# Scan stage of a two-layer kernel: the product with silu(z) taken from VectorE to ScalarE and GpSimd

## The chip, the cores and the metric

One core of one Trainium2 chip runs the whole program. The metric is device microseconds of one execution. Engines: PE is TensorE, DVE is VectorE, ACT is ScalarE, POOL is GpSimd, SP is SyncE.

## The reference

The input is (8, 1024, 48, 48) f32, L = 48 * 48 = 2304 positions. The first layer normalises it and cuts its 1024 channels into 16 groups of 64, which makes 8 * 16 = 128 independent sequences of 2304 steps. Each goes through a Mamba block:

```python
xz = jnp.einsum('bld,ed->ble', xc, in_proj_w)
xm, z = jnp.split(xz, 2, axis=-1)
...
h = dA * h + d_t[:, :, None] * B_t[:, None, :] * u_t[:, :, None]
y = jnp.einsum('bds,bs->bd', h, C_t)
...
y = ys.swapaxes(0, 1) + xconv * D_p
y = y * jax.nn.silu(z)
return jnp.einsum('bld,md->blm', y, out_proj_w)
```

d is 128 inner channels and s 16 states. A projection to 1024 channels follows, then the second layer, a gated group attention. Only the lines quoted concern the change.

## The kernel before, in words

Four stages follow one another: normalise, mamba (the scan stage, from about 950 to 15920 us of the span), project and gated_group. Only mamba is touched.

**Tiles.** A sequence is cut into CH = 3 chunks of LC = 768 positions (HB = 384 is half of one, what a PSUM bank takes). The 128 channels by 16 states of a chunk are 16 tiles of 128 partitions, which are the 16 scans of a chunk (DS = 16): four groups g of four tiles b. Partitions of a tile are 4 states by 32 channels. A step k is one scan; a sequence has STEPS = 48 steps.

**What one chunk does.** ACT makes the decay of a tile in psum_da (`decay`, L572), POOL the input terms of two tiles at a time in dbu (`input_terms`, L662), DVE scans a tile into h (`scan`, L766). Then h is multiplied by C: the tiles of group 0 by POOL (`times_c`, L670, two instructions), those of the groups 1 to 3 by DVE out of psum_c (L773, six instructions), which PE fills by a broadcast of a row of C (`c_row`, L409). PE adds the tiles up in psum_y (`y_add`, L426), on top of `diag` (L417), which starts psum_y with u times D. There is one psum_y. DVE's `gate` (L781) multiplies the finished y with silu(z) into z. PE's `out` (L434, L437) projects that chunk of z and adds the skip path into psum_w, ACT's `out` evacuates psum_w to ym (L579), and SP stores it.

**Beside it** stands the prelude of the next sequence. It fills psum_w, of which there is one too, piece by piece: u, z, bc and v (the step widths delta). The table USERS says at which step of a sequence which piece is filled; ACT evacuates it one step later (u L517, z L523, bc L534 to L541, softplus of v L547 to L551), DVE finishes delta (`finish_delta`, L752) two steps later, and POOL's `product` (du, L639) and `rest` and `low` (L646, L652) three and nine steps later. Each fill waits until the piece before has left psum_w.

**The order.** Every engine runs its queue in order, written out by hand as a loop over the steps st = 0 to 47 of a sequence p. The engines stand at different places of the stream at the same st:

```python
LEAD_SCAN = 8
LEAD_DA = LEAD_SCAN + DA_RING
LEAD_DBU = LEAD_SCAN + 2 * DBU_RING
USERS = {0: ("u", 0), 2: ("u", 1), 4: ("u", 2), 6: ("u", 3), 8: ("u", 4), 10: ("z", 0), 12: ("v", 0), 14: ("v", 1), 16: ("o", 0),
         18: ("z", 1), 20: ("bc", 0), 24: ("v", 2), 26: ("v", 3), 28: ("z", 2), 30: ("o", 1), 32: ("bc", 1), 34: ("z", 3),
         36: ("z", 4), 40: ("v", 4), 42: ("v", 5), 46: ("o", 2)}
```

DVE and PE work at scan st + 8, ACT makes the decay of st + 10 (DA_RING = 2 buffers: the decay of k waits until scan k - 2 is done), POOL the input terms of st + 14 (DBU_RING = 3 buffers of two: the terms of k and k + 1 wait until scan k - 5 is done). With r = (st + 8) % 16: the gate of DVE stands at r = 5 behind scan 5, `diag` of PE at r = 6, `out` of PE at st = 16, 30 and 46 (r = 8, 6 and 6), `out` of ACT one st later, behind the decay of that st. `out` is therefore in PE's queue ahead of the C row of r = 9, and in ACT's ahead of the decay for r = 12 in the first chunk and for r = 10 in the two others. POOL's own C products stand behind the input terms of k % 16 = 12 and 14.

Of the kernel before, what the change touches and what calls it, by code (L numbers as in the profile page):

```python
# [25 lines left out]
DS = 16  # L26
# [61 lines left out]
def mamba(nc, d, sequences):  # L88

    with ExitStack() as ctx:  # L90
# [62 lines left out]
        s_gate, s_of, s_oe = (sem(n) for n in ("gated_ready", "out_filled", "out_evacuated"))  # L153
# [197 lines left out]
        def _(pe):  # L351
# [59 lines left out]
            def diag(i, k):  # L411

                j, c, _, _ = where(k)
                pe.wait_ge(s_gate, i * CHUNKS + (k // DS + CREDIT))
                for a in range(2):
                    t = c * LC + a * HB
                    pe.matmul(psum_y[:, a, 0:HB], diag_d[:], u[j][:, t:t + HB], start=True, stop=False)  # L417
# [85 lines left out]
        def _(act):  # L503
            for s in (s_bcv, s_mid, s_da, s_carry, s_u, s_z, s_abs, s_exp, s_ln, s_silu_u, s_silu_z, s_oe):
                act.sem_inc(s, CREDIT)
# [6 lines left out]
            def evacuate_u(m, j, q):  # L512
                act.wait_ge(s_fill, m * len(FILLS) + nth(("u", q)))

                act.wait_ge(s_y, m * (CH * FOLDS) + (CREDIT - (CH + 1) * FOLDS + 1))
                s = wide(q)
                act.activation(u[j][:, s], psum_w[:, 0:s.stop - s.start], ACT.Identity, bias=conv_b[:]).then_inc(s_u, 1)  # L517
# [56 lines left out]

            def out(n, c):
# [27 lines left out]
            def body(i, last):  # L603
                for p in range(SEQS):
                    n, j = i * SEQS + p, p % 2
                    more = not (last and p == SEQS - 1)
                    for st in range(STEPS):
                        k = p * STEPS + st + LEAD_DA
                        if not (last and k >= BODY):
                            decay(i, k)  # L610
                        kind, e = USERS.get(st - 1, ("", 0))
# [16 lines left out]
        def _(pool):  # L628
            for s in (s_dbu, s_du, s_pmul, s_res, s_lo):
# [50 lines left out]

            product(0, 0, 0)
# [7 lines left out]
            def body(i, last):  # L689
                for p in range(SEQS):  # L690
                    n, j = i * SEQS + p, p % 2
                    for st in range(STEPS):
                        step(i, p * STEPS + st + LEAD_DBU, last)
                        if not (last and p == SEQS - 1):
# [12 lines left out]
        def _(dve):  # L707
# [3 lines left out]
            for s in (s_scan, s_mul, s_gate, s_delta):  # L711
# [64 lines left out]
            def gate(i, k):  # L776
                j, c, _, _ = where(k)
                dve.wait_ge(s_y, i * (CHUNKS * FOLDS) + (k // DS * FOLDS + FOLDS + CREDIT))
                dve.wait_ge(s_silu_z, i * SEQS + (k // STEPS + 1 + CREDIT))
                zc = halves(cut(z[j], c))  # L780
                dve.tensor_tensor(zc, zc, psum_y[:, :, 0:HB], ALU.mult).then_inc(s_gate, 1)  # L781

            def step(i, k, on):
# [7 lines left out]
                if r == 5 and not early:  # L791
                    gate(i, q0 - DS)
# [1305 lines left out]
```

## Time and profile before

| what | value |
|---|---|
| median of 3 runs | 20391.88 us (20390.27 to 20393.62) |
| the profiled execution | 20389.5 us, its span 20387.3 us |
| busy in the span | PE 75%, DVE 86%, ACT 56%, POOL 78% |
| scan stage | about 950 to 15920 us, DVE and POOL at nine tenths or more in all its slices |
| the gate, L781 | 384 instructions, 918 to 954 ns |

The profile is that of one execution. A busy share is an average over stages; the scan stage takes three quarters of the span. Rows of a timeline give the start, the length and the engine of an instruction, and in brackets how long the engine sat idle ahead of it and what released it. Instructions that follow one another on an engine overlap by some 0.05 to 0.1 us in these records, so starts are subtracted from starts.

### The profile page before, as it was taken

To read this page: it belongs to the slowest core of one execution; us is meant where nothing else is said; L and a number is where in the kernel's file an instruction comes from. 1 tells how busy PE (TensorE), PEld (TensorE's weight loads), DVE (VectorE), ACT (ScalarE), POOL (GpSimd) and SP (SyncE) were. 2 spreads that over 40 slices of the span, in tenths; PEclk is the share of its full clock that TensorE was granted. 3 is DMA by queue.
4 is the path that set the end of the run, shared out by engine and by line. 5 is a ranking of instruction groups with operands and counts; after the bars stand their busy time and mean duration, and the time that the engine had idled before them with its cause. 6 is when DMAs were issued, how large, how long until landed. Compare 5 with 4: busy or idle time off the path is not lost. (4 is left out here: it accounts for less than half of the span.)

```text
span 20387.3 us, 236366 instructions
## 1 busy us (share of the span) xinstructions
PE 15358.2 (75%) x59692; PEld 5858.8 (29%) x59692; DVE 17600.0 (86%) x14540; ACT 11469.0 (56%) x16181; POOL 15970.1 (78%) x5612
## 2 busy tenths in 40 slices
PE   6666777667777767677777777677777799989999
PEld 3211111111111111111111111111111455556666
DVE  5499999999999999999999999999999422258888
ACT  7666666666666666666666666666666211135555
POOL 4499999999999999999999999999999433324444
PEclk8766666666666666666666666666666899999999
DMA  5477777777777777777777777777777333323323
GB/s 208 148 177 175 179 177 175 179 177 174 179 177 175 179 177 175 179 177 175 178 177 178 177 174 179 178 174 179 177 174 178 116 112 111 111 83 117 110 110 112
DMA packets 1458824, 3295.80 MB, mean 162 GB/s; under 512 B 297201, under 2 KB 520196, under 8 KB 1430532
## 3 DMA queue, kind: packets, MB, share of 16 engines
q1 hardware_dynamic: 1457412, 3279.78, 62.3%
q8 instruction: 544, 8.91, 0.2%
q14 instruction: 868, 7.11, 0.1%
HBM read 2555.89 MB, written 700.71 MB: 160 GB/s over the span
## 5 line engine op out<-in xcount | busy, mean ns | idle before, releaser
L662 POOL TENSOR_TENSOR dbu<-du,bb 128x1536 f32<-128x1536 f32 x3072 | 10538.7, 3444 | 1022.9 <-DVE h L766 1002.6
L766 DVE TENSOR_TENSOR_SCAN h<-psum_da,dbu 128x768 f32<-128x768 f32 (+1 forms) x6144 | 10475.0, 1740 | 194.4 <-ACT psum_da L572 167.0
L572 ACT ACTIVATE psum_da<-delta,a_neg 128x768 f32<-128x768 f32 x6144 | 5516.7, 903 | 5006.9 <-DVE h L766 4954.3
L773 DVE TENSOR_TENSOR h<-h,psum_c 128x1536 f32<-128x1536 f32 x2304 | 3974.7, 1725 | 1.0 <-PE psum_c L409 1.0
L426 PE MATMUL psum_y<-h,fold 128*32 128x384 f32 x24576 | 3666.7, 708 | 1.3 <-DVE h L773 1.1
L409 PE MATMUL psum_c<-parts,pick 96*128 96x384 bf16 x2304 | 998.0, 433 | 3266.4 <-DVE h L773 3265.2
L670 POOL TENSOR_TENSOR h<-h,cb 128x1536 f32<-128x1536 f32 x768 | 2439.7, 3177 | 0.0
L1241 PE MATMUL proj_psum<-proj_y,proj_w 128*128 128x384 f32 x6144 | 1991.9, 487 | 17.2 <-ACT proj_y L1317 17.2
L409 PEld LDWEIGHTS psum_c<-parts,pick 96*128 96x128 bf16 x2304 | 233.1, 101 | 5565.6 <-DVE h L773 5471.7
L417 PE MATMUL psum_y<-u,diag_d 128*128 128x384 f32 x1536 | 1112.9, 879 | 531.3 <-DVE z L781 531.3
L1284 DVE SCALAR_TENSOR_TENSOR proj_xin<-proj_psum,proj_bias,proj_xin 128x768 f32<-128x768 f32 x192 | 195.3, 1017 | 1524.9 <-PE proj_psum L1241 1524.9
L1241 PEld LDWEIGHTS proj_psum<-proj_y,proj_w 128*128 128x128 f32 x6144 | 1168.6, 190 | 833.5 <-issue 20.8
L1346 POOL TENSOR_TENSOR proj_y<-proj_y,proj_rstd 128x768 f32<-128x768 f32 x192 | 340.8, 1817 | 1343.4 <-ACT proj_rstd L1314 1343.4
L386 PE MATMUL psum_w<-xs,w_z 64*128 64x512 f32 (+1 forms) x1280 | 1169.1, 1013 | 40.5 <-DVE delta L752 25.5
L393 PE MATMUL psum_w<-u,w_step 128*128 128x384 f32 x1536 | 1072.7, 794 | 0.0
L426 PEld LDWEIGHTS psum_y<-h,fold 128*32 128x32 f32 x24576 | 689.9, 134 | 1189.3 <-issue 1186.6
L1308 ACT ACTIVATE proj_sq<-proj_y 128x768 f32<-128x768 f32 x192 | 158.1, 841 | 1240.4 <-DVE proj_y L1263 871.4
L382 PE MATMUL psum_w<-xs,w_conv_a 128*128 128x512 f32 (+1 forms) x1280 | 746.1, 667 | 115.1 <-ACT ym L579 92.1
L417 PEld LDWEIGHTS psum_y<-u,diag_d 128*128 128x128 f32 x1536 | 446.9, 321 | 1276.0 <-DVE z L781 1045.3
L434 PE MATMUL psum_w<-z,w_out 128*64 128x384 f32 x1536 | 539.2, 797 | 337.1 <-DVE delta L752 336.0
L1989 POOL TENSOR_TENSOR gate_norm_in<-gate_rstd,gate_nb 128x1 f32<-128x1 f32 x64 | 12.1, 190 | 995.8 <-DVE gate_nb L1857 995.8
L639 POOL TENSOR_TENSOR du<-delta,u 128x768 f32<-128x768 f32 x384 | 696.7, 1814 | 69.5 <-DVE delta L752 69.5
(240 smaller groups left out, 19975.4 us busy)
## 6 DMA issues: line engine op xcount, KB each, us to landing
delta<-delta_spill SPq DMA_DIRECT2D x1536, 384.0 KB, 7.0
du<-delta_spill SPq DMA_DIRECT2D x1536, 384.0 KB, 12.5
bb<-bc_spill SPq DMA_DIRECT2D x6144, 96.0 KB, 2.5
delta_spill<-delta SPq DMA_DIRECT2D x384, 384.0 KB, 2.9
delta_spill<-du SPq DMA_DIRECT2D x384, 384.0 KB, 3.2
cb<-bc_spill SPq DMA_DIRECT2D x1536, 96.0 KB, 2.5
xs<-normed_input SPq DMA_DIRECT2D x640, 192.0 KB, 3.3
norm_x<-in_x SPq DMA_DIRECT2D x192, 384.0 KB, 6.2
```

The costliest lines, as they stand in the source:

```text
L382: pe.matmul(w, w_conv_a[:], xs[j][:, 3 + s.start:3 + s.stop], start=True, stop=False)
L386: pe.matmul(psum_w[:, 0:s.stop - s.start], w_z[:], xs[j][0:DM, 3 + s.start:3 + s.stop], start=True, stop=True).then_inc(s_fill, 1)
L393: pe.matmul(w, w_step[:], u[j][:, q * HB:(q + 1) * HB], start=False, stop=True).then_inc(s_fill, 1)
L409: pe.matmul(psum_c[:, 0:HB], pick[:, (g - 1) * P:g * P], parts[:, t:t + HB], start=True, stop=True).then_inc(s_c, 1)
L417: pe.matmul(psum_y[:, a, 0:HB], diag_d[:], u[j][:, t:t + HB], start=True, stop=False)
L426: ins = pe.matmul(psum_y[32 * b:32 * b + 32, a, 0:HB], fold[:], h[:, g * DB + b, a * HB:(a + 1) * HB], start=False, stop=(g == DB - 1), ti ...
L572: act.activation(psum_da[k % DA_RING][:, 1:LC + 1], delta4[k // DS % 2][:, b, :], ACT.Exp, scale=a_neg[:, g * DB + b:g * DB + b + 1]).then ...
L662: pool.tensor_tensor(dbu[k // 2 % DBU_RING][:, :, 1:LC + 1], du4[k // DS % 2][:, b:b + 2, :], spread(bb[g][:], 2, LC), ALU.mult).then_inc( ...
L670: pool.tensor_tensor(h[:, b:b + 2, 0:LC], h[:, b:b + 2, 1:LC + 1], spread(cb[:], 2, LC), ALU.mult).then_inc(s_pmul, 1)
L766: dve.tensor_tensor_scan(hk[:, t:LC + 1], psum_da[k % DA_RING][:, t:LC + 1], dbu[k // 2 % DBU_RING][:, k % 2, t:LC + 1], 0.0, ALU.mult, AL ...
L773: dve.tensor_tensor(h[:, g * DB:(g + 1) * DB, t:t + HB], h[:, g * DB:(g + 1) * DB, t + 1:t + 1 + HB], spread(psum_c[:, 0:HB], DB, HB), ALU ...
L1241: ins = pe.matmul(psum[q % 2][:, a, 0:HB], w[:, k, m * P:(m + 1) * P], y[e % TRIO][k][:, a * HB:(a + 1) * HB], start=(k == 0), stop=(k == ...
```

## The change

DVE's `gate` out of PSUM goes. In its place ACT copies psum_y to the chunk of u that `diag` and `product` have used up (`evacuate_y`, at r = 5, behind the decay of that step and ahead of the evacuation of the prelude's piece), and POOL multiplies that with silu(z) in SBUF (`gate`, at r = 6, behind the input terms and the C product of that step). `diag` now waits for ACT's copy; PE's `out` waits for POOL's product by the same semaphore as before, and ACT's u evacuations wait, in place of the last addition into psum_y, for the last gate of the sequence that had the same u buffer.

```diff
--- before.py
+++ after.py
@@ -150,7 +150,7 @@
         s_c, s_y = sem("c_broadcast"), sem("y_added")
         s_da, s_dbu, s_scan, s_carry = sem("da_ready"), sem("dbu_pairs_ready"), sem("scan_done"), sem("carry_copied")
         s_mul, s_pmul = sem("hc_by_vector"), sem("hc_by_pool")
-        s_gate, s_of, s_oe = (sem(n) for n in ("gated_ready", "out_filled", "out_evacuated"))
+        s_yc, s_gate, s_of, s_oe = (sem(n) for n in ("y_evacuated", "gated_ready", "out_filled", "out_evacuated"))
         s_st = sem("ym_stored")
 
         def halves(t):
@@ -411,7 +411,7 @@
             def diag(i, k):
 
                 j, c, _, _ = where(k)
-                pe.wait_ge(s_gate, i * CHUNKS + (k // DS + CREDIT))
+                pe.wait_ge(s_yc, i * CHUNKS + (k // DS + CREDIT))
                 for a in range(2):
                     t = c * LC + a * HB
                     pe.matmul(psum_y[:, a, 0:HB], diag_d[:], u[j][:, t:t + HB], start=True, stop=False)
@@ -501,7 +501,7 @@
 
         @block.scalar
         def _(act):
-            for s in (s_bcv, s_mid, s_da, s_carry, s_u, s_z, s_abs, s_exp, s_ln, s_silu_u, s_silu_z, s_oe):
+            for s in (s_bcv, s_mid, s_da, s_carry, s_u, s_z, s_abs, s_exp, s_ln, s_silu_u, s_silu_z, s_yc, s_oe):
                 act.sem_inc(s, CREDIT)
             act.sem_inc(s_st, 16)
             act.preload_act_table_set("natural_log_exp_and_others")
@@ -512,7 +512,7 @@
             def evacuate_u(m, j, q):
                 act.wait_ge(s_fill, m * len(FILLS) + nth(("u", q)))
 
-                act.wait_ge(s_y, m * (CH * FOLDS) + (CREDIT - (CH + 1) * FOLDS + 1))
+                act.wait_ge(s_gate, m * CH + (CREDIT - CH))
                 s = wide(q)
                 act.activation(u[j][:, s], psum_w[:, 0:s.stop - s.start], ACT.Identity, bias=conv_b[:]).then_inc(s_u, 1)
 
@@ -572,6 +572,12 @@
                 act.activation(psum_da[k % DA_RING][:, 1:LC + 1], delta4[k // DS % 2][:, b, :], ACT.Exp,
                                scale=a_neg[:, g * DB + b:g * DB + b + 1]).then_inc(s_da, 1)
 
+            def evacuate_y(i, k):
+
+                j, c, _, _ = where(k)
+                act.wait_ge(s_y, i * (CHUNKS * FOLDS) + (k // DS * FOLDS + FOLDS + CREDIT))
+                act.activation(halves(cut(u[j], c)), psum_y[:, :, 0:HB], ACT.Identity).then_inc(s_yc, 1)
+
             def out(n, c):
                 act.wait_ge(s_of, n * CH + (c + 1 + CREDIT))
 
@@ -608,6 +614,8 @@
                         k = p * STEPS + st + LEAD_DA
                         if not (last and k >= BODY):
                             decay(i, k)
+                        if (st + LEAD_SCAN) % DS == 5:
+                            evacuate_y(i, p * STEPS + st + LEAD_SCAN - 5 - DS)
                         kind, e = USERS.get(st - 1, ("", 0))
                         if kind == "o":
                             out(n, e)
@@ -626,7 +634,7 @@
 
         @block.gpsimd
         def _(pool):
-            for s in (s_dbu, s_du, s_pmul, s_res, s_lo):
+            for s in (s_dbu, s_du, s_pmul, s_res, s_lo, s_gate):
                 pool.sem_inc(s, CREDIT)
 
             def product(m, j, c):
@@ -678,6 +686,13 @@
                 if r == 14 and not (last and k >= BODY):
                     times_c(i, k - r, 2)
 
+            def gate(i, k):
+
+                j, c, _, _ = where(k)
+                pool.wait_ge(s_yc, i * CHUNKS + (k // DS + 1 + CREDIT))
+                pool.wait_ge(s_silu_z, i * SEQS + (k // STEPS + 1 + CREDIT))
+                pool.tensor_tensor(cut(z[j], c), cut(z[j], c), cut(u[j], c), ALU.mult).then_inc(s_gate, 1)
+
             product(0, 0, 0)
             for e in range(2):
                 rest(0, e)
@@ -691,6 +706,8 @@
                     n, j = i * SEQS + p, p % 2
                     for st in range(STEPS):
                         step(i, p * STEPS + st + LEAD_DBU, last)
+                        if (st + LEAD_SCAN) % DS == 6:
+                            gate(i, p * STEPS + st + LEAD_SCAN - 6 - DS)
                         if not (last and p == SEQS - 1):
                             kind, e = USERS.get(st - 3, ("", 0))
                             if kind == "v" and e % 2:
@@ -708,7 +725,7 @@
             for j in range(2):
                 dve.memset(xs[j][0:DM, 0:3], 0.0).then_inc(s_pad, 1)
                 dve.memset(xs[j][DM:P, 0:4], 0.0).then_inc(s_pad, 1)
-            for s in (s_scan, s_mul, s_gate, s_delta):
+            for s in (s_scan, s_mul, s_delta):
                 dve.sem_inc(s, CREDIT)
             dve.memset(ones3[:], 1.0).then_inc(s_wd, 1)
             for r in range(DA_RING):
@@ -773,13 +790,6 @@
                 dve.tensor_tensor(h[:, g * DB:(g + 1) * DB, t:t + HB], h[:, g * DB:(g + 1) * DB, t + 1:t + 1 + HB],
                                   spread(psum_c[:, 0:HB], DB, HB), ALU.mult).then_inc(s_mul, 1)
 
-            def gate(i, k):
-                j, c, _, _ = where(k)
-                dve.wait_ge(s_y, i * (CHUNKS * FOLDS) + (k // DS * FOLDS + FOLDS + CREDIT))
-                dve.wait_ge(s_silu_z, i * SEQS + (k // STEPS + 1 + CREDIT))
-                zc = halves(cut(z[j], c))
-                dve.tensor_tensor(zc, zc, psum_y[:, :, 0:HB], ALU.mult).then_inc(s_gate, 1)
-
             def step(i, k, on):
                 q = k + LEAD_SCAN
                 r, q0 = q % DS, q - q % DS
@@ -788,8 +798,6 @@
                     scan(i, q)
                 if r in (1, 3) and not early:
                     times_c(i, q0 - DS, 3, r // 2)
-                if r == 5 and not early:
-                    gate(i, q0 - DS)
                 if r > 8 and r % 2 and on(q):
                     times_c(i, q0, (r - 5) // 4, r // 2 % 2)
```

## Rows read from the trace of the kernel before

**Rows 1.** Busy time by engine, 3000 to 14700 us (inside the scan stage).
```profile
3000.00:14700.00 11700.00, 8249.03 (x30511) 2209.35 (x30511) 11458.54 (x7479) 7187.46 (x10669) 10912.77 (x3689) 0.66 0.73 177
```

**Rows 2.** Groups by line, same stretch: busy us, mean ns | idle before.
```profile
L639 POOL TENSOR_TENSOR du<-delta,u 128x768 f32<-128x768 f32 x298 | 540.9, 1815 | 0.0
...
L781 DVE TENSOR_TENSOR z<-z,psum_y 128x768 f32<-128x768 f32 x299 | 277.0, 926 | 0.0
...
L523 ACT ACTIVATE z<-psum_w 128x512 f32<-128x512 f32 x398 | 229.4, 576 | 0.0
...
L523 ACT ACTIVATE z<-psum_w 128x256 f32<-128x256 f32 x100 | 36.4, 364 | 0.0
```

**Rows 3.** Timeline of POOL, a middle chunk: start us, us long.
```profile
8037.45 3.44 POOL L662 TENSOR_TENSOR dbu<-du,bb 128x1536 f32<-128x1536 f32 x1 [1.98 <-DVE h L766]
8040.84 1.82 POOL L639 TENSOR_TENSOR du<-delta,u 128x768 f32<-128x768 f32 x1
8042.61 0.92 POOL L652 TENSOR_TENSOR lo<-bcv,mid 128x384 bf16<-128x384 f32 x1
8043.48 3.44 POOL L662 TENSOR_TENSOR dbu<-du,bb 128x1536 f32<-128x1536 f32 x1
8046.88 3.18 POOL L670 TENSOR_TENSOR h<-h,cb 128x1536 f32<-128x1536 f32 x1
```

**Rows 4.** Timeline of DVE, the same stretch.
```profile
8037.30 0.92 DVE L781 TENSOR_TENSOR z<-z,psum_y 128x768 f32<-128x768 f32 x1
8038.15 6.69 DVE L766 TENSOR_TENSOR_SCAN h<-psum_da,dbu 128x769 f32<-128x769 f32 x4
8044.76 1.72 DVE L773 TENSOR_TENSOR h<-h,psum_c 128x1536 f32<-128x1536 f32 x1
8046.41 3.40 DVE L766 TENSOR_TENSOR_SCAN h<-psum_da,dbu 128x769 f32<-128x769 f32 x2
```

**Rows 5.** Timeline of PE, the same stretch.
```profile
8041.14 1.55 PE L434 MATMUL psum_w<-z,w_out 128*64 128x384 f32 x4
8042.61 1.54 PE L437 MATMUL psum_w<-xs,w_skip 64*64 64x384 f32 x4
```

**Rows 6.** Timeline of ACT, the same stretch.
```profile
8044.28 0.49 ACT L579 ACTIVATE ym<-psum_w 128x384 f32<-128x384 f32 x1 [1.80 <-PE psum_w L437]
8044.67 0.20 ACT L569 ACTIVATE dbu<-h 128x2 f32<-128x2 f32 x1
8044.77 1.72 ACT L572 ACTIVATE psum_da<-delta,a_neg 128x768 f32<-128x768 f32 x2
```

**Rows 7.** Timeline of POOL and DVE, a sequence's last chunk.
```profile
8084.73 3.22 POOL L670 TENSOR_TENSOR h<-h,cb 128x1536 f32<-128x1536 f32 x1
...
8076.02 0.93 DVE L781 TENSOR_TENSOR z<-z,psum_y 128x768 f32<-128x768 f32 x1
...
8085.13 3.39 DVE L766 TENSOR_TENSOR_SCAN h<-psum_da,dbu 128x768 f32<-128x768 f32 x2
```

**Rows 8.** Timeline of POOL and DVE, a sequence's first chunk.
```profile
8122.52 3.18 POOL L670 TENSOR_TENSOR h<-h,cb 128x1536 f32<-128x1536 f32 x1
...
8114.08 0.93 DVE L781 TENSOR_TENSOR z<-z,psum_y 128x768 f32<-128x768 f32 x1
...
8116.84 0.56 DVE L752 SCALAR_TENSOR_TENSOR delta<-psum_w,soft 128x384 f32<-128x384 f32 x1 [0.16 <-ACT soft L551]
...
8128.66 1.73 DVE L773 TENSOR_TENSOR h<-h,psum_c 128x1536 f32<-128x1536 f32 x1
```

**Rows 9.** Busy time by engine, and timeline of PE, through the first u fills.
```profile
8081.00:8093.00 12.00, 9.23 (x36) 2.83 (x34) 12.00 (x8) 6.33 (x9) 12.00 (x5) 0.96 0.68 213
...
8086.31 1.13 PE L382 MATMUL psum_w<-xs,w_conv_a 128*128 128x512 f32 x2
8087.28 1.02 PE L383 MATMUL psum_w<-xs,w_conv_b 128*128 128x512 f32 x2
8090.22 0.34 PE L409 MATMUL psum_c<-parts,pick 96*128 96x384 bf16 x1 [1.93 <-DVE h L773]
```


## The prediction

> **What bounds the kernel now.** I read the page first (busy shares by slice), then the busy time of the scan stage, its groups of instructions, and last the timelines of the four engines through one sequence, since a moved step is worth what its place in four queues makes of it. In the scan stage VectorE (DVE) is busy 11458.5 of 11700 us and GpSimd (POOL) 10912.8 [rows 1]; ScalarE (ACT) has 61%, TensorE (PE) 71%. So DVE is the bound, POOL is close behind with 787 us idle, and PE and ACT look roomy. The product out of PSUM, L781, ran 299 times in this stretch [rows 2]: one chunk takes 11700 / 299 = 39.1 us, a sequence of three chunks 117.4 us, and there are 128 sequences and 384 chunks in all.
>
> Within a chunk let X be the end of scan r=5, where the product of the chunk before begins (r is the place in the 16 scans). In a middle chunk X is 8037.30: the product takes 0.85 us to the next instruction, four scans (r=6 to 9) follow, one C product, and scan r=10 begins at 8046.41 [rows 4]. DVE waits for nothing there. Who uses the gated z? PE's output projection (L434, L437), two steps later. It starts at 8041.14 and ends at 8042.61 + 1.54 = 8044.15 [rows 5]. Then ACT evacuates it (L579, 8044.28) and only after that makes the decays from r=10 on (L572, 8044.77) [rows 6], 1.6 us ahead of the scan that needs them. That small lead is what the change spends.
>
> **The change, part by part.** The DVE product goes: 0.926 us by the group, 0.85 us in place [rows 2, 4], 0.85 x 3 = 2.55 us a sequence if nothing else moved.
>
> ACT gains one evacuation of 128x768 out of PSUM. The nearest rows are the z evacuations, 576 ns for 512 columns and 364 ns for 256 [rows 2]: 0.212 us per 256, hence about 0.79 us; the ends are 0.576 and 1.15 (twice the 512). I take 0.79. It comes right after the decay for r=7, which starts at X + 0.1, so the y copy ends near X + 1.8. In middle and last chunks that is covered: behind it stand at most one z evacuation and a carry copy, then the decay for r=8, which ends near X + 3.2 and is needed at X + 3.3, after two scans of 1.65 us. PE's diagonal product for the next chunk, which needs psum_y free, moves from X + 0.9 to X + 1.9, in a stretch where PE waits anyway. In the first chunk it isn't covered: the softplus of the next sequence stands right behind it on ACT, and DVE already waited 0.17 us for that [rows 8]. The delta step at 8116.84 moves 0.8 us later, so in this chunk the freed 0.85 us is eaten at once.
>
> POOL gains a product of 128x768 f32. The row of the same shape is du, 1.815 us [rows 2], 1.8 in the timeline. No other price is near. POOL has 2.6 us idle a chunk [rows 1], so as a sum it fits. What matters is **where it stands in POOL's queue**: behind the input terms for k=12 of the new chunk and behind POOL's first C product (L670). Input terms wait until the scans that used their ring slot are done, k=10 for scan r=5 and k=12 for scan r=7, so POOL can't run ahead of X. In the middle chunk the rows give the whole chain: input terms 8037.45, du 8040.84, bc low part 8042.61, input terms 8043.48, C product 8046.88 and 3.18 long [rows 3]. The gate starts at 8050.0 = X + 12.7 and ends at X + 14.5. The old one ended at X + 0.9.
>
> Then follow those who wait. **Middle chunk.** PE's projection stands in PE's queue at r=6 and waits for the gate: start X + 14.65 (0.1 us of signal), 3.01 us long [rows 5], end X + 17.65. ACT's evacuation of it comes 0.13 us after, the next decay 0.49 us after that [rows 6], 0.86 us of decay, 0.15 us to DVE: scan r=10 starts at X + 19.3. DVE, without its product, is there at 9.11 - 0.85 = X + 8.26 and stalls 11 us. Against the 9.11 us of before the chunk is **10.2 us longer**. SP also stands behind this projection (its store and the load of xs); the loads of bb queued behind it at r=10 are needed only by input terms whose scans stand still too, so I cost them at nothing; without that cover they would add their landing time of a few us.
>
> **Last chunk of a sequence**: the same order, without the bc low part. X is 8076.02; the C product starts at 8084.73 and is 3.22 long less 0.07 of overlap [rows 7], so the gate runs from X + 11.86 to X + 13.67, the projection to X + 16.8, and with 0.13 + 0.39 (no carry copy) + 0.87 + 0.15 scan r=10 starts at X + 18.3. Before it was 8085.13 - 8076.02 = 9.11. **9.2 us longer.**
>
> **First chunk**: the projection stands two steps later and ACT's evacuation after r=11, so ACT is no bar: its next decay is due at r=12. What is late is PE's broadcast of C (L409), which stands behind the projection. POOL's C product starts at 8122.52 [rows 8], plus the 0.8 us of the softplus 8123.3, ends 8126.45; gate to 8128.25; projection to 8131.35; C row 0.5 us (0.34 at full clock [rows 9], taken longer at half); so DVE's C product starts at 8131.9 in place of 8128.66 [rows 8]. **3.2 us longer.** ACT: evacuation and decay end at 8132.8, before that C product ends; no more is added.
>
> Sum: 10.2 + 9.2 + 3.2 = 22.6 us a sequence, with the removed DVE work already in it. 128 x 22.6 = 2893 us, on the profiled execution's 20389.5 us: 23282. The median of the runs is 2.4 us above that execution, so **23285 us**. The first, and the last sequence without its preludes, change this by a few us. PE, POOL and DVE have time after each stall to be in step again by the next X: POOL idles behind DVE, DVE needs 8076.02 - 8046.41 = 29.6 us from scan r=10 to the next X [rows 4, 7], POOL's whole chunk is 10912.8 / 299 + 1.8 = 38.3 us [rows 1], of which 14.5 lie before its gate's end.
>
> [...]
>
> **Rivals.**
> 1. The clock stays low through the next sequence's u fills. Now it is 0.96 there and a fill takes 1.13 + 1.02 us; before each C row PE has 1.93 us left [rows 9]. With C row, folds and fill that is 3.04 us of PE a slot, 6.1 at half clock: 1.1 us too much in each of four slots, 4.4 us a sequence, 563 us: 23850. For it: the new idle of 10 us stands right before. Against it: at half clock PE is busy nearly without a gap once it resumes, as it was ahead of 8081, where the clock rose. [...]
> 2. ACT isn't what holds DVE (its decays get through) and only PE's late C row counts. It can't come before the projection's end plus 0.5 us, X + 18.2 in the middle and X + 17.3 in the last chunk, where DVE would want it two scans after X + 8.26, at X + 11.6: net 5.8 + 4.9 + 3.2 = 13.9 us, 1780 us: 22170. Against it: ACT's queue is in order.
> 3. Other side: the gate falls into POOL's idle time and nobody needs it early. For it: 1.8 us is less than the 2.6 us that POOL idles. Then DVE keeps 0.85 us in two chunks of three, 1.7 x 128 = 218 us: 20172. It decides at the gate's end: for scan r=10 at X + 8.26 it must end by X + 3.5. The rows put two input terms and a C product before it, so POOL would have to be 11 us ahead, and the ring forbids that.
> 4. The change doesn't do what it says: DVE is no less bound, since it waits in the product's place as long as that took, in every chunk as in the first: 20390. Against it: in the other two chunks nothing of DVE's waits there [rows 4].
>
> **How the numbers follow.** Forecast's mechanism 0.78, rival 1 0.14, rival 2 0.04, rival 3 0.03, rival 4 0.01. Unknown terms within the forecast: the y copy's 0.58 to 1.15 us shifts the first chunk alone, by -0.2 to +0.35; the signal times, 0.4 us a chunk, could be off by half; a projection at the higher clock gives 1.5 us back in one chunk of three. That is -2.2 to +1.2 us a sequence, 23000 to 23440. The range goes up into rival 1, where only a part of the fills is slow: 23000 to 23800. A measurement of this kernel tells about 0.2% (41 us) from no change; faster by more than that 0.03, within it 0.01, slower 0.96.
>
> **What would show it.** Right: POOL's new product ends 13.6 to 14.6 us after scan r=5 in two chunks of three; PE waits some 10 us for it ahead of L434; ACT waits for PE at its output evacuation, near 10 us; DVE waits for ACT's psum_da some 11 and 10 us ahead of scan r=10, about 2.7 ms in all, and some 2.5 to 3.5 us for psum_c once a sequence; POOL's wait for scans grows by over 2 ms. DVE's busy time in the stage falls by 0.3 ms, and its share goes from 98% to about 80%. Wrong: the gate starting before the C product, no long wait of L434 for POOL, or decays issued past the output evacuation. If u fills take twice their 1.13 + 1.02 us, rival 1 it is.

## The result: 23261.65 us, slower by 14%

The changed kernel takes 23261.65 us (median of four runs, 23253.93 to 23265.01) against 20391.08 us for the kernel before on the same chips: a ratio of 1.1408, with a 95% interval of 1.1393 to 1.1422. The forecast was 23285 us. Its profiled execution has a span of 23252.1 us. These are the changed kernel's lines of the groups that answer to [rows 1, 2]; line numbers have moved: the scans are L783, DVE's C products L790, input terms L670, POOL's C product L678, ACT's output evacuation L585. First the busy time by engine in the same 11700 us of the scan stage, then groups by line (busy us, mean ns | idle before and who ended it).

```profile
3000.00:14700.00 11700.00, 6969.25 (x25605) 1867.49 (x25606) 9432.62 (x6024) 6171.10 (x9200) 9621.33 (x3345) 0.63 0.61 148
```

```profile
L783 DVE TENSOR_TENSOR_SCAN h<-psum_da,dbu 128x769 f32<-128x769 f32 x2676 | 4560.5, 1743 | 962.5 <-ACT psum_da L572 961.0
...
L790 DVE TENSOR_TENSOR h<-h,psum_c 128x1536 f32<-128x1536 f32 x1506 | 2606.4, 1731 | 183.7 <-PE psum_c L409 183.7
L783 DVE TENSOR_TENSOR_SCAN h<-psum_da,dbu 128x768 f32<-128x768 f32 x1340 | 2278.0, 1741 | 898.7 <-ACT psum_da L572 897.0 <-POOL dbu L670 1.8
...
L694 POOL TENSOR_TENSOR z<-z,u 128x768 f32<-128x768 f32 x251 | 453.1, 1805 | 0.0
...
L434 PE MATMUL psum_w<-z,w_out 128*64 128x384 f32 x1004 | 388.2, 873 | 2222.1 <-POOL z L694 2222.1
```

No engine is near its bound any more: DVE is busy 80.6% (97.9% before), POOL 82.2% (93.3%), PE 59.6%, ACT 52.7%. A kernel in which every engine has time left and which is slower than one in which an engine had none is held by a chain across engines. The waits of the same stretch (us in total, times, longest) show its links:

```profile
ACT ym L585 <- PE psum_w L437: 2653.1, 251, 13.4
...
PE psum_w L434 <- POOL z L694: 2222.1, 251, 9.8
...
DVE h L783 <- ACT psum_da L572: 1857.9, 343, 11.4
```

PE waits once a chunk for POOL's product, up to 9.8 us, and ACT once a chunk for PE's projection, up to 13.4 us. DVE waits for ACT's decays, up to 11.4 us; the long ones of these 343 waits stand ahead of scan r=10 in the middle and the last chunk, the others are short. In the whole kernel DVE's wait for psum_da went from 167.0 us to 2824.6 us, and its new wait for psum_c is 283.1 us. DVE's idle time grew by 3112 us (2864.8 us of span and the 246.9 us of work that it lost); those two waits are 2940 us of it. The rest is small, such as the wait for the softplus below.

One middle chunk in the timelines of POOL, PE, ACT and DVE, to be laid beside [rows 3 to 6]. X, the end of scan r=5, is 8131.85 here (POOL starts 0.15 us after X in [rows 3, 4]).

```profile
8132.00 3.43 POOL L670 TENSOR_TENSOR dbu<-du,bb 128x1536 f32<-128x1536 f32 x1 [1.97 <-DVE h L783]
8135.38 1.81 POOL L647 TENSOR_TENSOR du<-delta,u 128x768 f32<-128x768 f32 x1
8137.14 0.92 POOL L660 TENSOR_TENSOR lo<-bcv,mid 128x384 bf16<-128x384 f32 x1
8138.02 3.43 POOL L670 TENSOR_TENSOR dbu<-du,bb 128x1536 f32<-128x1536 f32 x1
8141.40 3.16 POOL L678 TENSOR_TENSOR h<-h,cb 128x1536 f32<-128x1536 f32 x1
8144.52 1.80 POOL L694 TENSOR_TENSOR z<-z,u 128x768 f32<-128x768 f32 x1
```

```profile
8146.38 1.55 PE L434 MATMUL psum_w<-z,w_out 128*64 128x384 f32 x4 [9.81 <-POOL z L694]
8147.85 1.55 PE L437 MATMUL psum_w<-xs,w_skip 64*64 64x384 f32 x4
```

```profile
8149.53 0.49 ACT L585 ACTIVATE ym<-psum_w 128x384 f32<-128x384 f32 x1 [13.36 <-PE psum_w L437]
...
8150.01 1.72 ACT L572 ACTIVATE psum_da<-delta,a_neg 128x768 f32<-128x768 f32 x2
```

```profile
8138.57 1.73 DVE L790 TENSOR_TENSOR h<-h,psum_c 128x1536 f32<-128x1536 f32 x1
8151.11 3.41 DVE L783 TENSOR_TENSOR_SCAN h<-psum_da,dbu 128x769 f32<-128x769 f32 x2 [10.82 <-ACT psum_da L572]
```

The product starts at X + 12.67, the projection at X + 14.53, its evacuation at X + 17.68, and scan r=10 at X + 19.26, after 10.82 us without work. Between its first input terms at X + 0.15 and the product POOL had no idle time: what stands ahead of the product is POOL's own queue, worked off without a gap.

### The profile page after: what moved, and what is told of

It is laid out like the page before. It is cut to its first block and busy times, and to the rows that moved or that the text cites. A ratio compares the mean times of both kernels' runs of the same rounds, so it can differ in the third digit from the quotient of the medians.

```text
span 23252.1 us, 237472 instructions
## 1 busy us (share of the span) xinstructions
PE 15423.2 (66%) x59692; PEld 5873.6 (25%) x59692; DVE 17353.1 (75%) x14156; ACT 11690.3 (50%) x16565; POOL 16687.2 (72%) x5996
## 5 line engine op out<-in xcount | busy, mean ns | idle before, releaser
L670 POOL TENSOR_TENSOR dbu<-du,bb 128x1536 f32<-128x1536 f32 x3072 | 10561.6, 3442 | 3109.8 <-DVE h L783 3089.9
L783 DVE TENSOR_TENSOR_SCAN h<-psum_da,dbu 128x768 f32<-128x768 f32 (+1 forms) x6144 | 10460.6, 1743 | 2853.7 <-ACT psum_da L572 2824.6
L790 DVE TENSOR_TENSOR h<-h,psum_c 128x1536 f32<-128x1536 f32 x2304 | 3987.5, 1731 | 283.2 <-PE psum_c L409 283.1
L426 PE MATMUL psum_y<-h,fold 128*32 128x384 f32 x24576 | 3483.4, 674 | 1.3 <-DVE h L790 1.1
L434 PE MATMUL psum_w<-z,w_out 128*64 128x384 f32 x1536 | 593.8, 872 | 3390.3 <-POOL z L694 3390.3
L678 POOL TENSOR_TENSOR h<-h,cb 128x1536 f32<-128x1536 f32 x768 | 2433.7, 3169 | 0.0
L585 ACT ACTIVATE ym<-psum_w 128x384 f32<-128x384 f32 x384 | 188.6, 491 | 4054.1 <-PE psum_w L437 4054.1
L434 PEld LDWEIGHTS psum_w<-z,w_out 128*64 128x64 f32 x1536 | 114.4, 206 | 3797.0 <-POOL z L694 3568.4
L382 PE MATMUL psum_w<-xs,w_conv_a 128*128 128x512 f32 (+1 forms) x1280 | 795.1, 707 | 99.4 <-ACT ym L585 93.2
```

Source lines behind the costliest of these rows:

```text
L382: pe.matmul(w, w_conv_a[:], xs[j][:, 3 + s.start:3 + s.stop], start=True, stop=False)
L426: ins = pe.matmul(psum_y[32 * b:32 * b + 32, a, 0:HB], fold[:], h[:, g * DB + b, a * HB:(a + 1) * HB], start=False, stop=(g == DB - 1), ti ...
L670: pool.tensor_tensor(dbu[k // 2 % DBU_RING][:, :, 1:LC + 1], du4[k // DS % 2][:, b:b + 2, :], spread(bb[g][:], 2, LC), ALU.mult).then_inc( ...
L678: pool.tensor_tensor(h[:, b:b + 2, 0:LC], h[:, b:b + 2, 1:LC + 1], spread(cb[:], 2, LC), ALU.mult).then_inc(s_pmul, 1)
L783: dve.tensor_tensor_scan(hk[:, t:LC + 1], psum_da[k % DA_RING][:, t:LC + 1], dbu[k // 2 % DBU_RING][:, k % 2, t:LC + 1], 0.0, ALU.mult, AL ...
L790: dve.tensor_tensor(h[:, g * DB:(g + 1) * DB, t:t + HB], h[:, g * DB:(g + 1) * DB, t + 1:t + 1 + HB], spread(psum_c[:, 0:HB], DB, HB), ALU ...
```

## The experiments

A "sequence" is three chunks; a sequence's us times 128 gives the kernel's. Each kernel was compared with the kernel before on its own chip (20388.26 to 20389.54 us there).

**1. Same work, POOL's product one step earlier**

```diff
-                        if (st + LEAD_SCAN) % DS == 6:
-                            gate(i, p * STEPS + st + LEAD_SCAN - 6 - DS)
+                        if (st + LEAD_SCAN) % DS == 5:
+                            gate(i, p * STEPS + st + LEAD_SCAN - 5 - DS)
```

> The changed kernel with POOL's product one step earlier in its queue: at r=5, behind the input terms for k=10 alone, and ahead of du, the bc low part, the input terms for k=12 and the C product. POOL's work is the same to the instruction. Theory of the queue's order: the gate ends near X + 5.4 in middle and last chunks, scan r=10 starts near X + 10.1 in place of X + 9.1 before the change, and the first chunk costs nothing more: about +1.9 us a sequence over the kernel before, 20635 us (20550 to 20750). Rival, POOL's added load is what costs (it is the bound): the time stays near 23260.

Measured: 20717.74 us, a ratio of 1.016 (1.0144 to 1.0176). 2544 us of the 2870 are back with not an instruction less on any engine: the load isn't what the changed kernel loses by, the place is. It is 83 us above the expected point. That had 1.8 us of wait at r=10 in both chunks; DVE waits 0.33 us in the middle one and 2.56 us in the last, in sum 0.8 us a sequence less than expected. What is above the expected point stands elsewhere: in the first chunk ACT's copy still delays the softplus (DVE waits 1.73 us for it, against 0.16 in [rows 8], and the 0.85 us of its product that it saves covers only half of that), and a wait of 0.75 us for POOL's input terms is new between the middle and the last chunk. Why the two waits at r=10 differ, the timeline of PE in the middle and the last chunk shows in part:

```profile
8074.33 0.87 PE L434 MATMUL psum_w<-z,w_out 128*64 128x384 f32 x4 [0.68 <-POOL z L694]
8075.13 0.86 PE L437 MATMUL psum_w<-xs,w_skip 64*64 64x384 f32 x4
```

```profile
8113.94 1.55 PE L434 MATMUL psum_w<-z,w_out 128*64 128x384 f32 x4 [1.60 <-POOL z L694]
8115.41 1.55 PE L437 MATMUL psum_w<-xs,w_skip 64*64 64x384 f32 x4
```

The same eight matmuls take 1.66 us in the middle chunk and 3.02 in the last. The granted clock was 1.00 from 8074.3 to 8076 and 0.50 from 8113.9 to 8117. The other reason is POOL, here in its timeline of the middle and the last chunk (X is 8068.93 and 8107.59):

```profile
8069.08 3.43 POOL L670 TENSOR_TENSOR dbu<-du,bb 128x1536 f32<-128x1536 f32 x1 [1.98 <-DVE h L783]
8072.47 1.81 POOL L694 TENSOR_TENSOR z<-z,u 128x768 f32<-128x768 f32 x1
```

```profile
8105.31 6.81 POOL L670 TENSOR_TENSOR dbu<-du,bb 128x1536 f32<-128x1536 f32 x2
8112.09 1.79 POOL L694 TENSOR_TENSOR z<-z,u 128x768 f32<-128x768 f32 x1
```

In the middle chunk it waited 1.98 us for scan r=5, and its product started at X + 3.5. In the last it came to X busy: the second of its two input terms began at about 8108.7, and the product at X + 4.5.

**2. Only ACT's copy one step earlier**

```diff
-                        if (st + LEAD_SCAN) % DS == 5:
-                            evacuate_y(i, p * STEPS + st + LEAD_SCAN - 5 - DS)
+                        if (st + LEAD_SCAN) % DS == 4:
+                            evacuate_y(i, p * STEPS + st + LEAD_SCAN - 4 - DS)
```

> The changed kernel with only ACT's copy of y one step earlier (r=4, ahead of the softplus). POOL's product stays at r=6. Theory: in the middle and last chunk nothing changes, since POOL's chain starts from X; in the first chunk the softplus is no longer 0.8 us late, and with it the scan r=7 that lets the input terms of k=12 start: -0.8 us a sequence, about 23160 us. Rival, the copy's place is what costs the changed kernel most (ACT behind it): several hundred us or more come back.

Measured: 23162.23 us, 99 us less than the changed kernel, with waits of 10.95 and 9.90 us in the other two chunks, against 10.82 and 9.91 in the changed kernel. The copy's place costs what the forecast's first chunk gave it, 0.8 us, and no more.

**3. The chain shorter, and the chain longer**

```diff
+                if gk is not None and r == 12:
+                    gate(i, gk)
                 if r == 12 and not (last and k >= BODY):
                     times_c(i, k - r, 0)
```

(the call of `gate` behind the step goes; gk is its k, handed to the step)

> The changed kernel with POOL's product ahead of POOL's C product in the same step (behind the input terms for k=12): 3.13 us less in the chain, the work the same. If the chain holds DVE, every us taken from it comes back in each chunk until another wait takes over: 3.13 in the middle, 3.13 in the last, and in the first the 2.2 us of its wait for psum_c: 8.5 x 128 = 1085 us, 22180. Rival, load: no change.

```diff
                         if (st + LEAD_SCAN) % DS == 6:
+                            for a in range(2):
+                                pool.wait_ge(s_dummy, i * (2 * CHUNKS) + (2 * (p * CH + (st + LEAD_SCAN) // DS - 1) + a + 1 + CREDIT))
+                                pool.tensor_tensor(spare[:], spare[:], spare[:], ALU.mult).then_inc(s_dummy, 1)
                             gate(i, p * STEPS + st + LEAD_SCAN - 6 - DS)
```

(more lines allocate the spare tile and set it to zero)

> The changed kernel with two more POOL products of 384 columns on a spare tile (0.83 us each as the run with the extra POOL work showed) right ahead of the gate: the chain 1.6 us longer in all three chunks, 4.9 us a sequence, 23261 + 627 = 23890. If the chain weren't what holds DVE, POOL's idle time (over 2 ms in the stage now) would take it in: 23260 to 23300.

Measured: 22169.04 and 23901.95 us (two runs each), 1093 us less and 640 us more than the changed kernel. DVE's waits in the timelines, the shorter chain first:

```profile
8015.40 3.40 DVE L783 TENSOR_TENSOR_SCAN h<-psum_da,dbu 128x768 f32<-128x768 f32 x2 [6.78 <-ACT psum_da L572]
...
8101.78 3.41 DVE L783 TENSOR_TENSOR_SCAN h<-psum_da,dbu 128x769 f32<-128x769 f32 x2 [7.70 <-ACT psum_da L572]
```

```profile
8026.52 3.40 DVE L790 TENSOR_TENSOR_SCAN h<-psum_da,dbu 128x768 f32<-128x768 f32 x2 [11.60 <-ACT psum_da L574]
...
8074.81 1.75 DVE L797 TENSOR_TENSOR h<-h,psum_c 128x1536 f32<-128x1536 f32 x1 [3.73 <-PE psum_c L411]
...
8121.56 3.41 DVE L790 TENSOR_TENSOR_SCAN h<-psum_da,dbu 128x769 f32<-128x769 f32 x2 [12.52 <-ACT psum_da L574]
```

The last chunk waits 6.78 us, as before the edit 9.91 less the 3.13 taken out; the middle one 7.70 for 10.82. The first chunk's wait for psum_c, 2.18 us, is gone. With the longer chain the three are 11.60, 12.52 and 3.73 us. So in this range 1 us of POOL ahead of the product is about 1 us of DVE in each chunk, as long as there is a wait left to shorten.

**4. ACT's queue freed in the middle chunk**

```diff
+                        if st == 33:
+                            out(n, 1)
                         kind, e = USERS.get(st - 1, ("", 0))
-                        if kind == "o":
+                        if kind == "o" and e != 1:
                             out(n, e)
-                        elif kind and more:
+                        elif kind and kind != "o" and more:
```

> The changed kernel with ACT's evacuation of the projection moved two steps later in the middle chunk alone (behind the decays for r=10 and r=11), so that the decays no longer stand behind it. Theory of who waits last: the wait for psum_da before scan r=10 goes from the middle chunk, and in its place DVE's C product at r=11 waits for PE's C row, which stands behind the projection and the bc fill: it starts near X + 20.3 in place of X + 22.7 now: about -2.3 us a sequence, 22960 us, with a wait for psum_c of some 8 us a sequence. If ACT's queue alone were what holds DVE, the middle chunk would give back all of its 10 us: about 21960.

Measured: 23004.3 us, 257 us less. DVE's waits in a first, a middle and a last chunk:

```profile
8002.97 1.75 DVE L792 TENSOR_TENSOR h<-h,psum_c 128x1536 f32<-128x1536 f32 x1 [2.26 <-PE psum_c L409]
...
8048.95 1.75 DVE L792 TENSOR_TENSOR h<-h,psum_c 128x1536 f32<-128x1536 f32 x1 [8.43 <-PE psum_c L409]
...
8094.04 3.40 DVE L785 TENSOR_TENSOR_SCAN h<-psum_da,dbu 128x768 f32<-128x768 f32 x2 [9.91 <-ACT psum_da L572]
```

In the middle chunk the wait for psum_da at r=10 is gone, and the one for psum_c, 8.43 us, stands in its place: two waiters stood side by side, ACT the later of the two by some 2 us. The C row stands behind the projection, its evacuation and the bc fill. Freeing ACT's decays alone gives only those 2 us.

**5. The loads without the chain**

```diff
-                dve.tensor_tensor(zc, zc, psum_y[:, :, 0:HB], ALU.mult).then_inc(s_gate, 1)
+                dve.tensor_tensor(z[j][:, c * LC:c * LC + 1], z[j][:, c * LC:c * LC + 1], psum_y[:, 0, 0:1], ALU.mult).then_inc(s_gate, 1)
```

> The kernel before, with DVE's product out of PSUM cut to one column of 768 (the product with silu(z) is left out for the other columns); every wait stays. It prices what DVE can win by losing this product. Theory: 0.75 to 0.85 us in the middle and the last chunk, nothing in the first, where DVE then waits for the softplus instead: 128 x 1.6 = 205 us off, 20185 (20130 to 20260). Rival: POOL, close behind, takes the bound and nearly nothing is won (over 20340).

```diff
                         step(i, p * STEPS + st + LEAD_DBU, last)
+                        if (st + LEAD_SCAN) % DS == 6:
+                            for a in range(2):
+                                pool.wait_ge(s_dummy, i * (2 * CHUNKS) + (2 * (p * CH + (st + LEAD_SCAN) // DS - 1) + a + 1 + CREDIT))
+                                pool.tensor_tensor(spare[:], spare[:], spare[:], ALU.mult).then_inc(s_dummy, 1)
```

(more lines allocate the spare tile and set it to zero)

> The kernel before, with two more POOL products of 384 columns (1.8 us together, on a spare tile that starts at zero) at the place where the changed kernel has its gate; nobody waits for them. It prices POOL's load alone. Theory: the middle chunk has 2 us of POOL idle per chunk left before scan r=5 and takes it in: 20391 to 20430. Rival, load is what costs the changed kernel: clearly more, in thousands.

> Both of these edits together (one column of DVE's product, two more POOL products that nobody waits for; the product with silu(z) is left out for the other columns): the engine loads of the changed kernel without its chain from POOL to PE to ACT. Theory: some 20250 (20180 to 20350), about 3000 us under the changed kernel, so that its whole loss is the chain. Rival: at or above 20600.

Measured: 20170.94 us with one column left of DVE's product (ratio 0.9892, 0.9875 to 0.9908), 20470.47 us with the extra POOL work (1.0041, 1.0027 to 1.0056), and 20468.35 us with both (1.0038, 1.0023 to 1.0052). The first and the third leave out the product with silu(z) for the other 767 columns, so they price loads and give no usable output. The first is 218 us under the kernel before, which is the price in rival 3. But the third is the second: once POOL carries 1.65 us a chunk more, DVE's freed time is worth nothing. (The two extra products took 0.83 us each, 0.15 us a chunk less than the product of 1.80 us that they stand for, and ACT's copy isn't in these kernels: they come near the changed kernel's loads and don't reach them.) Busy time of the stage, of the kernel with POOL's extra alone and of that with both:

```profile
3000.00:14700.00 11700.00, 8256.02 (x30334) 2182.89 (x30333) 11405.33 (x7438) 7132.10 (x10612) 11316.33 (x4267) 0.66 0.73 176
```

```profile
3000.00:14700.00 11700.00, 8205.53 (x30332) 2183.60 (x30332) 11173.97 (x7438) 7117.12 (x10614) 11315.18 (x4267) 0.67 0.73 176
```

POOL is busy 96.7% in both, DVE 97.5% and 95.5%. DVE's waits for POOL's input terms in the same two kernels (us in total, times, longest), where the kernel before has none:

```profile
DVE h L774 <- POOL dbu L666: 71.3, 144, 1.4
```

```profile
DVE h L774 <- POOL dbu L666: 168.1, 164, 1.9
```

What DVE gains by its shorter product goes into its waits: 97 us more for POOL's input terms, 75 us more for the softplus (178.4 for 103.6) and 55 us more for ACT's decays (174.1 for 119.1). Why the last grew isn't shown. The chain costs 2793 us, the difference between this kernel and the changed one, where about 3000 were expected; the gain over the kernel before that I expected isn't there.

**6. Looking for an order that pays**

```diff
+                        if (st + LEAD_SCAN) % DS == 4:
+                            gate(i, p * STEPS + st + LEAD_SCAN - 4 - DS)
                         step(i, p * STEPS + st + LEAD_DBU, last)
-                        if (st + LEAD_SCAN) % DS == 6:
-                            gate(i, p * STEPS + st + LEAD_SCAN - 6 - DS)
```

(with ACT's copy at r=4, as in experiment 2)

> The changed kernel with ACT's copy of y at r=4 and POOL's product at r=4, ahead of the input terms for k=10, where POOL waited 2 us for scan r=5 in the kernel before. Same work on every engine. Theory of the order: the copy ends before X, the gate near X + 1.8, ahead of the X + 3.5 at which it starts to hold ACT; no wait for psum_da at r=10, the first chunk's softplus isn't delayed, DVE keeps up to 0.85 us a chunk (at most -326 us); POOL's busy time a chunk (38.3 us) leaves little of that unused: 20100 us (20050 to 20250). Rival, POOL's load: not under 20391, since POOL's queue holds the same work as in the changed kernel.

```diff
-                        if not (last and k >= BODY):
-                            decay(i, k)
+                        for kk in {31: (k, k + 1), 32: (), 47: (k, k + 1), 0: ()}.get(st, (k,)):
+                            if not (last and kk >= BODY):
+                                decay(i, kk)
```

(with the copy at r=4 and the product at r=5; one more decay stands ahead of the loop)

> The changed kernel with ACT's copy at r=4, POOL's product at r=5 (behind the input terms for k=10, which POOL can't start before X, so that it doesn't wait for the copy), and ACT's decay for r=10 issued ahead of the evacuation of the projection in the middle and last chunks. Same work as the changed kernel. Theory: the projection ends near X + 8.5, its evacuation near X + 9.1, the decay for r=11 is in time at X + 10, and DVE has no wait at r=10; POOL's load (38.3 us a chunk) and DVE's are then nearly equal: 20250 (20150 to 20400). Rival: ACT's order isn't all, PE's C row behind the projection and the fill makes DVE wait for psum_c at r=11: 20400 to 20700.

```diff
+                        if (st + LEAD_SCAN) % DS == 4:
+                            evacuate_y(i, p * STEPS + st + LEAD_SCAN - 4 - DS)
                         if not (last and k >= BODY):
                             decay(i, k)
-                        if (st + LEAD_SCAN) % DS == 5:
-                            evacuate_y(i, p * STEPS + st + LEAD_SCAN - 5 - DS)
```

(with the product at r=4, ahead of POOL's step)

> The kernel with copy and product at r=4, and now the copy ahead of the decay for r=6 instead of behind it, 0.9 us earlier. In the run with both at r=4 POOL was the bound and waited 0.89 and 1.53 us a sequence for the copy. Theory: it wins back some 0.8 us twice a sequence, at the price of a decay that is just in time at scan r=6: about 20427 - 150 = 20280 (20220 to 20420), under the kernel before. Rival: what POOL doesn't wait for the copy it waits for scan r=5, one instruction later, as the ring forbids it to be ahead, or the late decay costs as much: 20400 to 20500.

Measured: 20427.21 us (1.0018, 1.0009 to 1.0027), 20596.47 us (1.0101, 1.0084 to 1.0118) and 20352.89 us (0.9982, 0.9973 to 0.9991). The first two were expected faster than the kernel before. The first is 39 us above it, less than the 41 us that I call clear of no change, and the second is slower by 1%. The second shows three small waits of DVE a sequence that replace the large one:

```profile
8041.08 3.40 DVE L784 TENSOR_TENSOR_SCAN h<-psum_da,dbu 128x768 f32<-128x768 f32 x2 [1.28 <-POOL dbu L671]
...
8066.02 1.76 DVE L784 TENSOR_TENSOR_SCAN h<-psum_da,dbu 128x768 f32<-128x768 f32 x1 [0.78 <-ACT psum_da L572]
8069.01 1.75 DVE L791 TENSOR_TENSOR h<-h,psum_c 128x1536 f32<-128x1536 f32 x1 [1.24 <-PE psum_c L409]
```

For the first and the third it is POOL, here at its product with what it waited for:

```profile
8016.29 1.82 POOL L694 TENSOR_TENSOR z<-z,u 128x768 f32<-128x768 f32 x1 [0.89 <-ACT u L579]
...
8056.07 1.82 POOL L694 TENSOR_TENSOR z<-z,u 128x768 f32<-128x768 f32 x1 [1.53 <-ACT u L579]
```

```profile
8014.57 3.45 POOL L670 TENSOR_TENSOR dbu<-du,bb 128x1536 f32<-128x1536 f32 x1 [0.67 <-DVE h L783]
8019.09 1.81 POOL L694 TENSOR_TENSOR z<-z,u 128x768 f32<-128x768 f32 x1 [1.07 <-ACT u L579]
...
8102.08 3.43 POOL L670 TENSOR_TENSOR dbu<-du,bb 128x1536 f32<-128x1536 f32 x1 [1.23 <-DVE h L783]
```

With the copy ahead of the decay POOL waits for it 1.07 us once a sequence in place of 0.89 + 1.53 us, and 74 us come back, half of what was expected: part of the wait has only gone over to the ring (0.67 and 1.23 us for scans). In the whole stretch from 3000 to 14700 us POOL's wait for the copy falls from 272.5 to 107.5 us, and its wait for scans rises from 31.0 to 137.3 us. That version is 0.2% faster than the kernel before, by 37 us, again less than 41 us; it is all that this division of work was seen to give.

## Why the prediction was right, and where it was off

**The mechanism and its sum held.** By its steps, in us from X:

| step | forecast | measured |
|---|---|---|
| ACT's copy of y | 0.79 long | 0.79 |
| middle chunk: product starts | 12.7 | 12.67 |
| projection starts | 14.65 | 14.53 |
| scan r=10 starts, wait before it | 19.3, 11 | 19.26, 10.82 |
| last chunk: product, scan r=10 | 11.86, 18.3 | 11.82, 18.23 |
| first chunk: DVE's C product later by | 3.2 | 3.12 |
| a sequence | 22.6 | 22.4 |

The last chunk's and the first chunk's lines, in the timelines of POOL and DVE (X is 8041.08 and 8088.36 by POOL's first input terms):

```profile
8041.25 3.43 POOL L670 TENSOR_TENSOR dbu<-du,bb 128x1536 f32<-128x1536 f32 x1 [1.98 <-DVE h L783]
...
8052.90 1.80 POOL L694 TENSOR_TENSOR z<-z,u 128x768 f32<-128x768 f32 x1
...
8088.51 3.44 POOL L670 TENSOR_TENSOR dbu<-du,bb 128x1536 f32<-128x1536 f32 x1 [2.36 <-DVE h L783]
```

```profile
8059.31 3.40 DVE L783 TENSOR_TENSOR_SCAN h<-psum_da,dbu 128x768 f32<-128x768 f32 x2 [9.91 <-ACT psum_da L572]
```

```profile
8091.81 0.56 DVE L769 SCALAR_TENSOR_TENSOR delta<-psum_w,soft 128x384 f32<-128x384 f32 x1 [1.73 <-ACT soft L551]
...
8106.06 1.75 DVE L790 TENSOR_TENSOR h<-h,psum_c 128x1536 f32<-128x1536 f32 x1 [2.18 <-PE psum_c L409]
```

The delta step waits 1.73 us for the softplus, and the C product comes 17.7 us after X for 14.58 in [rows 8]. The sum, 10.15 + 9.12 + 3.12 = 22.39 us, times 128 is 2866 us, 5 us from the measured 2870.6; the forecast's 2893 was 0.04 to 0.08 us a chunk too long. The sum takes the projection at the 3.01 us of [rows 5] in every chunk. In the whole changed kernel a matmul of L434 took 844 to 902 ns, in the kernel before 486 to 902 ns. The stretches below are that of [rows 5] in the kernel before and, in the changed kernel, those around the projection of a first and of a middle chunk; the granted clock, third from the end, is 0.50 in all three:

```profile
8041.10:8044.20 3.10, 3.06 (x9) 0.59 (x8) 3.10 (x3) 0.91 (x1) 3.10 (x3) 0.50 1.02 261
```

```profile
8103.00:8107.00 4.00, 4.00 (x17) 0.60 (x13) 1.82 (x2) 1.28 (x3) 4.00 (x2) 0.50 0.00 0
8146.00:8150.00 4.00, 3.02 (x8) 0.59 (x8) 0.00 (x0) 0.47 (x2) 4.00 (x3) 0.50 0.00 0
```

The C row behind the projection of the first chunk, 0.5 us in the forecast, took 0.50 us (at 8105.53, in the second of these stretches). The 1.5 us that the range takes for a projection at a higher clock are shown by no run: in the changed kernel no projection was that fast, and in experiment 1 the eight matmuls took 1.36 us less at a granted 1.00 than at 0.50. The signals of 0.1 us (POOL to PE) and 0.15 us (ACT to DVE) were my estimates; in the middle chunk shown above it was 0.06 and some 0.2 us. One sum of the forecast doesn't come out: the three unknown terms that it names for its own mechanism add up to -2.3 to +0.95 us a sequence, not -2.2 to +1.2. From -2.3 the lower end would be 22990, 10 us under the stated one; the measured time is far from both. Experiments 1 and 3 show that the place in POOL's queue, not the load, is the cause, and 4 that both ACT and PE stand behind it, in the order that the forecast had.

**One step was mis-sized: POOL's load.** "POOL has 2.6 us idle a chunk, so as a sum it fits" costed it at nothing. Alone, some 1.65 us a chunk of it costs 81 us (experiment 5). All of POOL's idle time in the kernel before lies at the places where the ring keeps it from going ahead (787.1 us, each time until a scan of DVE); in other stretches it works without a gap, from 8037.45 to 8075 for one. In the changed kernel DVE waits only 1.8 us for POOL's input terms in the whole stretch: the load is hidden under the other waits and didn't touch the forecast. It does touch **rival 3**, which was given 20172 us: that is the time without DVE's product at POOL's old load. With nearly the load that the change adds, at the place where the change puts it, it was 20468, slower than before; the best order that I ran gave 20353. Whether a still better one exists is open: POOL is busy 97.9% in that version. The same term is missing in the expectations of experiments 1 and 6 and of the loads together, which came out 73 to 346 us too low. It isn't all of the gap: in experiment 1 the softplus of the first chunk has a part, and in experiment 6 the order with the early decay also waits for ACT and PE.

**Rival 1 happened in part, without its price.** The clock did stay low through the first of the u fills, in PE's timeline of the last chunk:

```profile
8054.76 1.55 PE L434 MATMUL psum_w<-z,w_out 128*64 128x384 f32 x4 [8.94 <-POOL z L694]
8056.23 1.55 PE L437 MATMUL psum_w<-xs,w_skip 64*64 64x384 f32 x4
8058.54 2.07 PE L382 MATMUL psum_w<-xs,w_conv_a 128*128 128x512 f32 x2 [0.76 <-ACT ym L585]
8060.40 1.92 PE L383 MATMUL psum_w<-xs,w_conv_b 128*128 128x512 f32 x2
8062.11 0.53 PE L409 MATMUL psum_c<-parts,pick 96*128 96x384 bf16 x1
```

```profile
8041.00:8054.00 13.00, 2.93 (x4) 1.17 (x4) 8.41 (x6) 3.44 (x4) 12.75 (x5) 0.50 0.30 102
8054.00:8062.00 8.00, 6.48 (x12) 1.92 (x13) 2.69 (x2) 2.11 (x3) 7.21 (x3) 0.50 0.26 73
8062.00:8072.00 10.00, 9.44 (x53) 2.83 (x52) 10.00 (x7) 6.38 (x9) 6.93 (x2) 0.89 0.73 196
```

Columns as in [rows 9]; the clock is the third number from the end: 0.50, 0.50, 0.89. The first fill takes 2.07 + 1.92 us, nearly twice the 1.13 + 1.02 of [rows 9]; the C row behind it ends at 8062.64, in time for DVE at 8062.68, but by only 0.04 us. DVE waits for psum_c 84 times in the whole stretch, once a sequence, and that is the wait of the first chunk: the slow fill never cost it anything. The next two fills took 1.16 + 1.02 and 1.13 + 1.02 us. The clock was 0.50 through the wait and the projection, and 0.89 right after, with PE busy 94%. In the kernel before, ahead of 8081, PE was busy without a gap for some 4 us at 0.50; the clock was 0.57 from 8081 to 8082 and 1.00 in the next us. But in the middle chunk of the changed kernel shown above it was still 0.50 from 8150 to 8160, with PE busy 8.46 of 10 us: what makes it rise isn't shown. **Rival 2** is excluded for the middle chunk by experiment 4: the wait for ACT was there, and the last. Its price was too low as well: with ACT's decays let through, the C product of the middle chunk came at X + 20.2 (X is 8028.76 there), where rival 2 had the C row at X + 18.2, because it left out the evacuation and the bc fill between the projection and the C row. **Rival 4** by the result.

Of the signs named in advance, ACT's wait at the output evacuation was given as near 10 us and is 12.5 to 13.4: ACT arrives there some 4.3 us after X, and the forecast's own X + 17.7 less that is 13.4. The one for psum_c was given as 2.5 to 3.5 us and is 2.18. DVE's busy time in the stage was to fall by 0.3 ms; in the whole kernel it fell by 246.9 us.

SP also stands behind the projection and was costed at nothing. In the stretch from 3000 to 14700 us the computing engines of the changed kernel wait for one kind of DMA only (us in total, times, longest):

```profile
POOL bcv L654 <- DMA bc_spill<-bcv: 39.2, 36, 2.1
```

DVE doesn't wait for a DMA at all, and for POOL's input terms only the 1.8 us named above. The loads of bb, for which the forecast names a landing time of a few us, landed in 2.5 us (median) in the kernel before. So SP's delay reached DVE by no path that the trace shows; it was not tried alone.

## What to carry to other kernels

A step that moves to another engine takes a place in that engine's queue, and everything that waits for it inherits what stands ahead of it there. Before asking whether the engine has time left, walk the queue from the last event that it can't pass (here the ring's scan) to the new instruction, then down the line of waiters, and compare the end with the slack of the instruction behind the last of them: 0.93 us of DVE's work moved here cost 7.5 us a chunk. And price the load by itself: here DVE was busy 98% and POOL 93%, and 1.65 us a chunk more on POOL took away all that a shorter DVE product had given.

## What the runs showed of the hardware

The projection's eight matmuls took 1.66 us in one chunk of experiment 1 (granted clock 1.00), behind 0.68 us of idle time, and 3.02 us (0.50) behind a wait of 1.60 us there and of 9.81 us in the changed kernel, but 3.01 us (0.50) also in [rows 5], where PE didn't wait: one wait just ahead doesn't tell whether the granted clock will be 0.50 or 1.00. The copy out of PSUM of 128x768 on ACT took 0.79 us, on the line through the 512 and 256 column rows of [rows 2]; it reads two halves of 384 columns, which is what this kernel fills of each 512 columns of psum_y. A POOL product of 128x384 f32 with one tile as both inputs and output took 0.83 us, the bc low part of the same size, with two other tiles as inputs and bf16 output, 0.92 us [rows 3]; what makes the difference isn't shown.
